# First expert tile taken from two units, a shorter late table, and the last two tiles summed by token on TensorE

### What does this kernel compute?

```python
def cond(x, label, wi, wo, swi, swo, g1, g2):
    s0 = relu(x @ swi[0]) @ swo[0]
    s1 = relu(x @ swi[1]) @ swo[1]
    eo = relu(x @ wi[label]) @ wo[label]              # one of 5, by the batch's label
    gate_in = concat([eo[:, 0], s0[:, 0], s1[:, 0]])  # first token of each batch
    w = softmax(relu(gate_in @ g1) @ g2)
    return eo * w0 + s0 * w1 + s1 * w2

def ffn(X, Wg, bg, W1, W2, W3):
    topv, topi = top_k(X @ Wg + bg, 2)
    w = softmax(topv)
    xs = X[:, :, None, :] * w[..., None]
    out = X
    for e in range(8):
        y = (silu(xs @ W1[e]) * (xs @ W3[e])) @ W2[e]
        out = out + where(topi == e, y, 0).sum(2)
    return out

return x + ffn(cond(x, ...), ...)
```

### What was edited?

A table for the first tile alone is made behind two units (`first_full`, `first_past`, `first_table`); that tile's load waits for the rows of two units, its u1 product is issued ahead of the routing of unit 3 and its u3 product behind it. The early table then covers tiles 1 to 4. The pair weights of unit 3 come from a silu of the difference of the top two logits, divided by that difference, in place of an exponential, so that ScalarE's table of silu is loaded earlier; part of this is on GpSimd. The late table's rows are computed a step earlier and in fewer operations. SyncE stores 5 paddings where it stored 6. The gated sum of unit 3 is made in two halves. `pair_out` is cleared once with zeros (1 MB, from SyncE), the last two tiles are no longer scattered into it; for each of them VectorE compares the numbers 0 to 1023 with the slot's token number, and TensorE multiplies this matrix of ones and zeros with the tile's result, 16 products of 128x128 in all, whose sums VectorE adds to the base.

```diff
-SP_PADS = 6
+SP_PADS = 5
...
+    sp.dma_start(pair_out.rearrange("(p r) d -> p r d", r=PAIRS),
+                 pad[:, 0:D].unsqueeze(1).to_broadcast([P, PAIRS, D])).then_inc(s_zero, 16)
...
         sp.dma_start(slot_x[:, i, :], slot_rows[bass.ds(r, P), :]).then_inc(s_tile[i], 16)
     sp.wait_ge(s_tab, 2)
-    first_rows = [row_of(j) for j in range(EARLY - 1)]
-    sp.wait_ge(s_rows_out[0], 16 * TOPK * TPB * (NU - 1))
-    for j in range(EARLY):
-        load_tile(0, j, first_rows[j] if j < len(first_rows) else None)
+    r = row_of(0)
+    sp.wait_ge(s_rows_out[0], 16 * TOPK * TPB * (NU - 2))
+    load_tile(0, 0, r)
+    sp.wait_ge(s_tab, 4)
+    next_rows = [row_of(j) for j in range(FIRST, EARLY)]
+    sp.wait_ge(s_rows_out[1], 16 * TOPK * TPB)
+    for j in range(FIRST, EARLY):
+        load_tile(0, j, next_rows[j - FIRST])
     pad_slots(sp, range(SP_PADS))
     sp.wait_ge(s_tab, 5)
     late_row = row_of(EARLY)
-    used = count_used(sp)
-    sp.wait_ge(s_fill, 16 * (E + 1))
-    sp.wait_ge(s_rows_out[1], 16 * TOPK * TPB)
+    sp.wait_ge(s_fill, 16 * (E + 2))
+    sp.wait_ge(s_rows_out[2], 16 * TOPK * TPB)
     for j in range(EARLY, STEPS):
         load_tile(0, j, late_row if j == EARLY else None)
+    used = count_used(sp)
...
-        with sp.If(used > j):
+        with sp.If(used > j + 2):
             wait_stored(j)
-            if j + 1 < TILES:
...
-    for j in range(ALWAYS - OUTS, ALWAYS):
+    for j in range(ALWAYS - 2 - OUTS, ALWAYS - 2):
         wait_stored(j)
-    wait_others(ALWAYS)
+    wait_others(ALWAYS - 2)
...
+        r = rows[:, TOPK * TPB * u:TOPK * TPB * (u + 1), D + 2]
+        count(r.rearrange("p (t k) -> p t k", k=TOPK), [[1, TPB], [0, TOPK]], start=TPB * u, mult=NT)
...
+    def last_gap():
+        pool.wait_ge(s_top, TPB * NU)
+        link(pool.tensor_tensor(gap[:, :], top_v[:, :, 1], top_v[:, :, 0], ALU.subtract))
+        pool.tensor_scalar(gap[:, :], gap[:, :], -1e-12, None, ALU.min).then_inc(s_gap, 1)
+    def last_pair_weights():
+        w = weight_of_pair[:, NT - TPB:, :]
+        pool.wait_ge(s_rex, TPB * NU)
+        pool.wait_ge(s_grec, 1)
+        link(pool.tensor_tensor(w[:, :, 1], exp2[:, :], denom[:, :], ALU.mult))
+        link(pool.tensor_scalar(w[:, :, 0], w[:, :, 1], -1.0, 1.0, ALU.mult, ALU.add))
...
-        pool.wait_ge(s_pw, u + 1)
+        if u < NU - 1:
+            pool.wait_ge(s_pw, u + 1)
+        else:
+            last_pair_weights()
...
-                                    rows[:, r, :], None).then_inc(s_rows_out[u == NU - 1], 16)
+                                    rows[:, r, :], None).then_inc(s_rows_out[max(u - 1, 0)], 16)
...
     scatter(2)
-    lo_parts(7)
     add_base(0, NT - TPB)
+    last_gap()
...
-    for j in range(TILES):
-        if j < ALWAYS:
+    pool.wait_ge(s_w13h, 2 * E)
+    pool.wait_ge(s_w13ld, 5)
+    pool.iota(token_no.rearrange("p (t q) -> p t q", q=P), pattern=[[1, NT], [NT, P]], base=0, channel_multiplier=0,
+              allow_small_or_imprecise_dtypes=True).then_inc(s_tno, 1)
+    pool.wait_ge(s_zero, 16)
+    for j in range(TILES - 2):
+        if j < ALWAYS - 2:
...
-            with pool.If(used > j):
+            with pool.If(used > j + 2):
...
             w13_hi_of(e, 1)
             if n == 0:
                 chosen_wi_hi(u + 1)
-        gate_exp_of(u)
+        if u < NU - 1:
+            gate_exp_of(u)
...
             copy_hT(j - 1, 1 - p)
     slot_x_hi(0, 0)
+    gate_exp_of(NU - 1)
+    A(silu_first[:, :], f32(xT_hi[:, 0:1]), ACT.Silu)
+    silu(0, 0, 0)
     slot_x_hi(1, 1)
     rows_of(NU - 1)
-    pair_exp_of(NU - 1)
-    A(gate_sum[:, :], gate_sum[:, :], ACT.Silu)
-    for j in range(HEAD):
+    last_pair_silu()
+    pad_slots(act, range(SP_PADS, E - 1))
+    slot_x_hi(2, 0)
+    for j in range(1, HEAD):
         step(j, j % 2, j)
-        pad_slots(act, range(SP_PADS + j, E)[:1])
+        if j == 1:
+            pad_slots(act, range(E - 1, E))
...
         dve.wait_ge(s_gex, u + 1)
         link(V.reciprocal(gate_rec[:, :], gate_sum[:, :]))
         link(V.tensor_scalar(gate_w[:, u, :], gate_exp, gate_rec[:, 0:1], None, ALU.mult))
+    def combine_half(u, h):
+        y = yT[:, h * P:(h + 1) * P]
+        if h == 1:
+            dve.wait_ge(s_down, SRC * (u + 1))
+        else:
+            dve.wait_ge(s_log, u)
+        for q in range(SRC):
+            w = gate_w[:, u, GATE_OF[q]:GATE_OF[q] + 1]
+            o = cond_out[:, u % 2, h * BANK + q * P:h * BANK + (q + 1) * P]
+            if q == 0:
+                ins = V.tensor_scalar(y, o, w, None, ALU.mult)
+            else:
+                ins = V.scalar_tensor_tensor(y, o, w, y, ALU.mult, ALU.add)
...
+    def first_full():
+        dve.wait_ge(s_tot, 1)
+        V.tensor_scalar(tl_cnt[:, :], total_ps[0], float(P), None, ALU.is_ge).then_inc(s_dve, 1)
+        steps[0] += 1
+    def first_past():
+        dve.wait_ge(s_dve, steps[0])
+        link(V.tensor_tensor(tl_pre[:, :, :], upto[:, :, :], tl_cnt[:, :].unsqueeze(1).to_broadcast([1, E, E]), ALU.mult))
+        link(V.tensor_reduce(tl_cum[:, :], tl_pre[:, :, :], AX_X, ALU.add))
+        V.tensor_scalar(tl_before[:, 1:], tl_cum[:, :], 0.0, None, ALU.is_le).then_inc(s_dve, 1)
+        steps[0] += 1
+    def first_table():
+        dve.wait_ge(s_dve, steps[0])
+        link(V.tensor_reduce(tl_exp[:, 0:1], tl_before[:, 1:], AX_X, ALU.add))
+        V.tensor_scalar(tile_exp[:, 0:FIRST], tl_exp[:, 0:1], float(E - 1), None, ALU.min).then_inc(s_tab, 1)
+        V.tensor_scalar(tile_row[:, 0:FIRST], tl_exp[:, 0:1], float(REGION), None, ALU.mult).then_inc(s_tab, 1)
+    def first_used():
+        link(V.tensor_tensor(tl_first[:, 0:E], tl_before[:, 0:E], tl_before[:, 1:], ALU.subtract))
...
+        link(V.tensor_tensor(tl_left[:, :], tl_cnt[:, :], tl_first[:, 0:E], ALU.subtract))
...
-        link(V.tensor_scalar(tl_ahead[:, 1:], tl_cum[:, :], float(EARLY), None, ALU.min))
-        V.tensor_tensor(tl_used[:, 0:E], tl_ahead[:, 1:], tl_ahead[:, 0:E], ALU.subtract).then_inc(s_dve, 1)
-        steps[0] += 1
-        link(V.scalar_tensor_tensor(tl_late[:, :], tl_ahead[:, 1:2].to_broadcast([1, LATE]), float(P),
+        link(V.tensor_scalar(tl_ahead[:, 1:], tl_cum[:, :], float(NEXT), None, ALU.min))
+        link(V.tensor_tensor(tl_left[:, :], tl_ahead[:, 1:], tl_ahead[:, 0:E], ALU.subtract))
+        link(V.tensor_tensor(tl_used[:, 0:E], tl_left[:, :], tl_first[:, 0:E], ALU.add))
...
+            first_table()
         for e in BEFORE_CHOICE[u]:
             w13_lo_of(e)
...
+        for e in BEHIND_SLOTS[u]:
+            w13_lo_of(e)
         if u == NU - 1:
+            first_used()
             early_full()
             early_experts()
             early_rows()
-        for e in BEHIND_SLOTS[u]:
-            w13_lo_of(e)
-        gate(u)
+        elif u == NU - 2:
+            first_full()
+            gate_input(u)
+            gate_spread(u)
+            first_past()
+            gate_max(u)
+            gate_weights(u)
...
-    def late_past():
+    def late_cumulated():
         link(V.tensor_tensor(tl_left[:, :], tl_all[:, :], tl_used[:, 0:E], ALU.subtract))
-        past_experts(tl_left, LATE)
-    def late_experts():
-        V.tensor_scalar(tiles_used[:, :], tl_cum[:, E - 1:], float(EARLY), None, ALU.add).then_inc(s_tab, 1)
-        link(V.tensor_reduce(tl_exp[:, :], tl_past[:, :, :], AX_X, ALU.add))
-        V.tensor_scalar(tile_exp[:, EARLY:], tl_exp[:, :], float(E - 1), None, ALU.min).then_inc(s_tab, 1)
+        cumulate(tl_left)
     def late_rows():
+        link(V.tensor_tensor(tl_past[:, :, :], tl_cum[:, :].unsqueeze(1).to_broadcast([1, LATE, E]),
+                             tile_no[:, 0:LATE].unsqueeze(2).to_broadcast([1, LATE, E]), ALU.is_le))
         link(V.scalar_tensor_tensor(tl_skip[:, :], tl_used[:, 1:], float(REGION // P), tl_all[:, :],
                                     ALU.add, ALU.subtract))
         skipped(LATE)
-        link(V.scalar_tensor_tensor(tl_row[:, :], tl_sum[:, :], float(P), tl_late[:, :], ALU.mult, ALU.add))
-        V.tensor_scalar(tile_row[:, EARLY:], tl_row[:, :], float(E * REGION), None, ALU.min).then_inc(s_tab, 1)
+        V.scalar_tensor_tensor(tile_row[:, EARLY:], tl_sum[:, :], float(P), tl_late[:, :], ALU.mult,
+                               ALU.add).then_inc(s_tab, 1)
+    def late_experts():
+        V.tensor_scalar(tiles_used[:, :], tl_cum[:, E - 1:], float(EARLY), None, ALU.add).then_inc(s_tab, 1)
+        with nc.allow_low_precision(reason="a sum of a few ones"):
+            V.tensor_reduce(tile_exp[:, EARLY:], tl_past[:, :, 0:E - 1], AX_X, ALU.add).then_inc(s_tab, 1)
...
-    combine(NU - 1)
+    gate_input(NU - 1)
+    early_used()
+    gate_spread(NU - 1)
     slot_x_lo(0, 0)
+    gate_max(NU - 1)
+    gate_weights(NU - 1)
+    combine_half(NU - 1, 0)
+    combine_half(NU - 1, 1)
+    choose(NU - 1)
     slot_x_lo(1, 1)
-    choose(NU - 1)
     count_choices(NU - 1)
-    pair_weights(NU - 1)
+    gap_reciprocal()
     slots(NU - 1)
```

(143 more changed lines are left out.)

38 lines of the change are left out of this document (24 added, 14 removed).

### What did one profiled run look like?

One profiled execution on the slowest core, in us unless ns is written; L12 is line 12 of the kernel. 1 busy time (PEld: TensorE's weight loads), 2 busy tenths in 40 slices (PEclk: granted clock), 3 DMA queues, 4 the chain that ended last, 5 costly groups with the idle time before them and its releaser, 6 DMA issues.

```text
span 130.8 us, 2992 instructions
## 1 busy us (share of the span) xinstructions
PE 112.1 (86%) x854; PEld 101.6 (78%) x855; DVE 60.3 (46%) x221; ACT 65.7 (50%) x139; POOL 55.9 (43%) x71
## 2 busy tenths in 40 slices
PE   6898999999999899888985999999999999991000
PEld 6798999999999799766873998888999888890000
DVE  0500367525755634676980555333345543440063
ACT  3584578867845840177532654564556445530000
POOL 6230740389178758905833333332443333446000
PEclk9999999999999999999999999999999999999555
DMA  4999999999302001222422222111112000001373
GB/s 88 311 283 334 368 363 379 382 316 298 106 21 66 1 21 57 62 55 70 116 81 65 67 63 60 27 29 23 41 39 56 32 20 25 20 23 45 93 279 122
DMA packets 18434, 16.04 MB, mean 123 GB/s; under 512 B 2272, under 2 KB 14565, under 8 KB 18418
## 3 DMA queue, kind: packets, MB, share of 16 engines
q1 hardware_dynamic: 16976, 13.57, 34.1%
q0 software_dynamic: 1152, 2.13, 5.1%
q10 hardware_dynamic: 290, 0.14, 0.4%
HBM read 12.57 MB, written 3.52 MB: 123 GB/s over the span
## 4 chain that ended last, share of the span: by engine, by line
PE 61%; DMA 13%; DVE 10%; issue 5%; ACT 4%; POOL 3%; SPq 2%; POOLq 0%
PE cond_out L951 12%; PE bank L1072 6%; PE small L1081 5%; PE bank L1081 5%; PE cond_out L895 5%; PE cond_out L893 5%; PE cond_out L894 5%; PE bank L893 4%; DMA wi_raw<-slot_rows 3%; DMA wi_raw<-pair_out 3%; PE bank L894 3%; PE bank L895 3%; DMA wi_raw<-in_L_cond_swi 3%; POOL slot_rows L406 2%; DMA slot_rows<-rows,slot_u 2%
## 5 line engine op out<-in xcount | busy, mean ns | idle before, releaser
L441 POOL DMA_INDIRECT pair_out<-y_sb,pair_no x20 | 19.7, 983 | 35.2 <-DVE y_sb L825 32.8
L951 PE MATMUL cond_out<-h_sb,wo_sb 128*128 128x128 f32 x192 | 24.6, 279 | 0.3 <-ACT h_sb L481 0.3
L406 POOL DMA_INDIRECT slot_rows<-rows,slot_u x16 | 16.2, 1011 | 19.5 <-DVE slot_u L698 15.9
L951 PEld LDWEIGHTS cond_out<-h_sb,wo_sb 128*128 128x128 f32 x192 | 22.7, 192 | 0.7 <-issue 0.5
L549 ACT ACTIVATE h_sb<-cond_out,wi_raw 128x512 f32<-128x512 f32 x20 | 13.7, 686 | 18.1 <-PE cond_out L895 18.1
L893 PE MATMUL cond_out<-w_hi,slot_xlo 128*128 x40 | 17.5, 437 | 0.0
L811 DVE TENSOR_TENSOR slot_xlo<-tokens_ps,slot_xhi 128x128 fp32r<-128x128 f32 x18 | 5.2, 289 | 24.3 <-ACT slot_xhi L545 24.3
L481 ACT ACTIVATE h_sb<-bank 128x512 f32<-128x512 f32 x22 | 13.0, 598 | 6.0 <-PE bank L895 5.3
L895 PE MATMUL cond_out<-w_hi,slot_xhi 128*128 x40 | 15.8, 396 | 0.0
L894 PE MATMUL cond_out<-w_lo,slot_xhi 128*128 x40 | 15.7, 391 | 0.0
L817 DVE SCALAR_TENSOR_TENSOR h_sb<-cond_out,wi_raw,h_sb 128x512 f32<-128x512 f32 x20 | 14.8, 740 | 0.0
(11 more groups left out here) (129 smaller groups left out, 180.0 us busy)
## 6 DMA issues: line engine op xcount, KB each, us to landing
w_raw<-in_L_ffn_W SPq DMA_DIRECT2D x16, 256.0 KB, 4.9
w_sb<-in_L_ffn_W SPq DMA_DIRECT2D x8, 256.0 KB, 5.8
wi_raw<-slot_rows SPq DMA_DIRECT2D x20, 66.0 KB, 1.9
wi_raw<-in_L_cond_wi SPq DMA_DIRECT2D x4, 256.0 KB, 4.5
wo_sb<-in_L_cond_wo SPq DMA_DIRECT2D x4, 256.0 KB, 5.7
wi_raw<-pair_out SPq DMA_DIRECT2D x4, 256.0 KB, 3.9
wi_raw<-in_L_cond_swi SPq DMA_DIRECT2D x2, 256.0 KB, 3.5
wo_sb<-in_L_cond_swo SPq DMA_DIRECT2D x2, 256.0 KB, 4.2
```

Source lines behind the costliest of these rows:

```text
L406: pool.indirect_dma_start(slot_rows[:, :], bass.IndirectOffsetOnAxis(slot_u[:, r:r + 1], 0), rows[:, r, :], None).then_inc(s_rows_out[u == ...
L441: pool.indirect_dma_start(pair_out[:, :], bass.IndirectOffsetOnAxis(pair_no[:, j % STEPS:j % STEPS + 1], 0), y_sb[:, j % OUTS, :], None, b ...
L951: ins = mm(o, wo_sb[:, wi_of(u, q), k, :], h_sb[:, q, k * S + h * P:k * S + (h + 1) * P], start=(k == 0), stop=(k == KC - 1))
```

### How long did it take before?

| | |
|---|---|
| median of 3 runs | 133.9 us (133.49 to 134.27) |
| the profiled execution | 132.68 us, span in the trace 130.8 us |
| granted TensorE clock, mean | 0.961 |
| PE busy | 112.1 us (86%) |
| ACT busy | 65.7 us (50%) |
| DVE busy | 60.3 us (46%) |
| POOL busy | 55.9 us (43%) |
| PE's share of the chain that ended last | 61%, DMA 13%, DVE 10% |

### What did the forecast say?

The prediction took TensorE to bound the kernel through the long row of expert tiles, one step in about 2.8 us. Sum: 133.9 - 2.4 (head) - 2.0 (end) = 129.5 us, range 128.0 to 131.5.

### Did it help?

The kernel now needs 1.4% more time.

The changed kernel took 135.7 us in the median (133.67 to 136.97, 20 runs), the kernel before 132.93 us (131.91 to 135.03, 20 runs). The ratio is 1.0136, 95% interval 1.0103 to 1.0169: slower by 1.4%. Times in this text are medians of all runs, while ratios compare only the executions in the faster of two states, so a ratio can differ from the quotient of two medians (here 1.021).

The account below looks back on a forecast made before the run.

Parts of the forecast that it names:

- The first tile from two units: Head of the tiles: the first tile's up product moves into the hole of twenty dummy products from 53.64, gaining 1.0 us.
- The late table ready some 2 us earlier: Head, at tile 5: its 1.61 us load wait largely goes, some small VectorE waits stay, gaining 1.4 us.
- the head's predicted 2.4 us: Head of the tiles: 1.0 us from the first tile's up product plus 1.4 us from the late table.
- The end: After the last tiles: earlier read-back, token products covering it, one added sum exposed; this leaves 2.0 us gained.
- the two comparisons of 1024 columns: On VectorE, for the last two tiles: they should fit in its idle time; no size given.
- 2.69 us: At the end: the read-back waits for the scatter issued at 116.81, not 119.50, so starts 2.69 us earlier, near 119.15.
- the fourth added sum: At the end: of four added sums of 0.43 us, three hide behind the read-back and the fourth doesn't.
- another side: Early steps and end: VectorE holds up TensorE, half-clock token products take 4 us longer, exposed: 134.8 us; chance slower 0.03.

### Why was the prediction wrong?

Predicted was 129.5 us, 4.4 us less than the kernel before; measured was 135.7 us against 132.93 us, ratio 1.0136. The main cause: the change did fill the holes it was aimed at, but put instructions in places where TensorE waits for them in a new way. Two such places make the outcome. The token products stand behind the common end of nested branches, where TensorE reaches them 2.4 us after their data is ready; with the same products inside the branches the kernel took 132.97 us beside 134.05 us for the kernel before, ratio 0.9959 in place of 1.0136. And the table with the experts of the late tiles was computed a step later on VectorE; with that table computed ahead of the step of tile 2 the kernel took 133.84 us beside 134.05 us, ratio 1.0049. With both moved it took 131.39 us beside 133.08 us, ratio 0.9869 (0.9799 to 0.9938), so these two placings account for 2.7%, more than the whole loss of 1.4%.

**The first tile from two units, 1.0 us gained: too high.** Routing of the last unit began no earlier (56.13 against 56.05), since the gated sum in two halves ended at 56.07 and not 55.42. The second tile's up product started at 58.87 against 59.38, so 0.5 us. Then it was lost: ScalarE stored two paddings ahead of its copy of tile 2, did no other work for 2.96 us, and TensorE waited 1.60 us at 62.25. With those stores put behind the tile steps that wait was gone.

**The late table ready some 2 us earlier, so that tile 5 comes when it is wanted, 1.4 us gained: this step failed.** Tile 5 was indeed not waited for any more. But the late table has two parts, rows for SyncE and experts for TensorE, and the prediction looked at the rows alone. The rows were ready at 66.54 against 67.21, 0.7 us earlier. The experts were ready at 67.90 against 64.96, 2.94 us later: 1.06 us because VectorE got tile 2 from ScalarE later, the rest because the experts now stood behind the rows and a tile step, and because one small operation took 1.17 us where it took 0.14 us. TensorE's code waits for the whole late table, then reads the number of tiles and the expert of tile 4 (which the early table already holds) into registers, and only then goes on with tile 3. It went on 1.60 us behind the table in the kernel before, 1.64 us in the changed kernel and 1.63 to 1.83 us in five variants: at 66.56 before, at 69.54 after. (In the variant with both placings and the padding stores mended it was 2.05 us.) The account closes: 2.98 us later here, 1.77 us less between this point and the transpose of tile 5 (4.53 us before, 2.76 us in the two variants with the experts moved and the padding stores left as they were, which did not wait for tile 5 and ran at full clock), and 1.58 us more because this execution ran that stretch, from 69.54 to 73.88, at a mean granted clock of 0.61 (4.34 us against 2.76 us). That makes 2.79 us, and the last down product ended 2.78 us later. As the clock part is not in every execution, these 2.8 us are this execution's and not the head's share of the median. In the variant with the experts moved, whose wait there was half as long, the granted clock was 1.00 in that stretch; the clock fell there in the three kernels with that wait at 2.1 to 2.2 us and not in the four with 0.4 to 1.3 us. So of the head's predicted 2.4 us nothing was left; the head of the change with the old end took 134.54 us beside 134.05 us, ratio 1.0037 (0.9981 to 1.0094).

**The end, 2.0 us gained: this step failed too.** It cost about 0.8 us in the profiled execution (13.54 us from the last down product to the end of the span, 12.72 us before). The read-back did wait for an earlier scatter, and the two comparisons of 1024 columns fitted into idle time at 0.75 us each; that much was right. Two things were missing. First, the sum had the products start right behind the last copy. They started 2.43 us behind it, ran their first part at 1.2 GHz (mean granted clock 0.61 from 124 to 128 us) and took 5.44 us, not 4.2 us. With the products in the branch the gap was 0.16 us and they took 4.2 us. The profile names no one whom TensorE waited for, so that the gap is the fetch of instructions from another place is inferred, but from close facts. Moving the code removes the gap. In the kernel before and in the four kernels whose branches end with the last down product a 16 KB instruction packet begins 0.2 to 0.3 us behind that product; in the three with the token products inside the branch none does, and such a packet begins within 0.2 us of the end of the token products instead. And in the three kernels with the products behind the branches this packet took 0.92, 1.38 and 1.59 us, and the products started 1.6 us behind its end each time. The Trainium skill (page "Runtime: NRT & Kernel Launch", section "Instruction fetch mechanics") says that a taken branch to code outside the fetched pages has to load its page by DMA before the engine goes on; the trace agrees, with 2.4 to 3.1 us for it in three kernels here. Second, the read-back started 3.74 us behind the issue of the last scatter, against 2.34 us before and 2.50 us with the products in the branch. In the late case two of the scatter's 32 packets come about 1 us late, the first of them when the instruction packet ends (122.0); the trace does not say which DMA engine carried either. The kernel before had the same pair of late packets, at 119.2 and 119.6, but in the scatter issued at 116.81, behind which one more came. It is this scatter that the prediction let the read-back wait for, and it put the read-back near 119.15, ahead of these packets. Measured from the last down product, the read-back started 1.3 us earlier than before, where the prediction had 2.69 us.

Even with the code well placed, the end gained 0.9 us and not 2.0 us (11.81 us from the last down product to the end, with both placings mended). The read-back then started 2.5 us earlier relative to the last down product, near the 2.69 us reckoned, as the instruction packet was out of its scatter's way, but VectorE took 1.6 us longer from there: the fourth added sum, and a wait of 1.18 us for the second part of the read-back, which the kernel before had not. No run tried why that part landed later. In the traces, a 16 KB instruction packet begins at the end of the token products, now in the midst of the read-back, and in all three kernels with the products in the branch the waited-for sum starts 1.6 us behind that packet's end (packets of 1.61, 1.49 and 1.07 us, waits of 1.17, 1.18 and 0.86 us). So the load of code seems to have been moved, with a part of its cost.

The prediction named another side, with VectorE's comparisons and tables holding up TensorE in each early step and the products 4 us longer at half clock, at 134.8 us, and gave a slower kernel 3 in 100. Of that side a part came true: a table did hold up TensorE, but at one place, the comparisons did not, and the half clock made the products 1.2 us longer. That 134.8 us lies near the measured time is in part luck. The chance of 3 in 100 was too small: a change that reorders VectorE in a stage where TensorE waits on tables needs every consumer of each table followed, and only one was.

The rest of the head is a chain of limits close together. With the padding stores as before on top of both placings, the experts were ready at 63.70, tile 5 was transposed at 69.66 and the last down product ended at 116.88, 1.2 us ahead of the kernel before; the span was 128.3 us against 130.8 us, so 2.5 us of the predicted 4.4 us. With all three paddings late instead (and nothing else mended) tile 5 waited 2.01 us for them and the kernel took 135.17 us beside 134.05 us, ratio 1.0147 (1.0037 to 1.0257), though its last down product, at 118.64, was 2.2 us ahead of the changed kernel's; 14.2 us went into its end.

### What carries over to other kernels?

When a step is moved on an engine that makes control data (tile numbers, row numbers, counts), list every engine that reads each piece, and see what it waits for beyond what it reads, and add the time between the data and the reader's first work; here TensorE needed 1.6 us behind the table. Code that must start at once behind data-dependent branches belongs inside the branch, even if it is repeated seven times, as the common end behind nested branches cost 2.4 us here; then look at what runs when that branch is left, as a packet of instructions came there too. A mended wait is worth only the distance to the next one, so look at the second and third latest inputs of the same step before giving it a price.

### What was not expected of the hardware?

- Behind the copy of the last result TensorE stood for 2.4, 2.9 and 3.1 us in three kernels at the same place, a jump from nested branches to the code behind them; with the code in the branch it stood for 0.16 us. In all three the scatter that was under way from another engine had two packets about 1 us or more behind the others, the first of them at the end of a 16 KB instruction packet.
- ScalarE did no other work for 2.96 us around two stores with an address from a register. Their row numbers were ready 0.5 us after it stopped (59.10), so about 1.2 us went into each store; 1.6 us of the whole came out on TensorE.
- A VectorE operation on 8 numbers took 1.15 to 1.17 us instead of 0.15 us in five kernels, and ended each time within 0.04 us of the end of an addition on GpSimd (65.68 and 65.65 in the changed kernel). In the two kernels in which VectorE did it before that addition it took 0.15 and 0.16 us. The Trainium skill (page "SBUF — State Buffer", section "SBUF: two separate sides") says that a VectorE operation with two inputs in SBUF and a GpSimd operation that reads SBUF exclude each other, the first to start going first. The trace agrees that one waits, but the operation that starts first in the records (64.51 against 64.92) is the one that ends last. No run isolated this.
